# The addition before the second root, and the shift after it, moved from VectorE to GpSimd for batches 0 to 13

### Which function is being tuned?

```python
def _layernorm(x, axis=-1, eps=1e-05):
    m = jnp.mean(x, axis=axis, keepdims=True)
    v = jnp.var(x, axis=axis, keepdims=True)
    return (x - m) / jnp.sqrt(v + eps)

# x: (16, 112, 256), ctx_1024: (16, 375, 256)
# cross attention of _layernorm(x) over ctx
q = x_n @ Wq.T + bq ; k = ctx @ Wk.T + bk ; v = ctx @ Wv.T + bv
x = x + softmax(q @ k.T) @ v
# feed-forward: a second _layernorm, then one more inside, with gamma and beta
xn = (x_n - mu) * rsqrt(var + 1e-05) * gamma + beta
scale = max(|xn|) / 127                     # one maximum over all batches
xq = round(clip(xn / scale, -127, 127)) * scale
wq = alpha * sign(w) * (|w| > 0.7 * mean(|w|))
x = x + xq @ wq.T
```

### Which lines change?

For batches below 14, POOL itself waits for `mv2` (mean and variance), adds the constant, takes the root, and multiplies out the shift. Batch 14 keeps the order of before; batch 15 has no shift, and keeps its addition on DVE.

```diff
+    ROOTS_ON_POOL = 14
@@ POOL @@
             def root_x1(b):
                 if not 0 <= b < B:
                     return
+                if b < ROOTS_ON_POOL:
+                    pool.wait_ge(mv2_ready, b + 1)
+                    nc.gpsimd.tensor_scalar(ve2[:, b:b + 1], mv2[:, b, 1:2], EPS * EPS / (1.0 + EPS), None, ALU.add).then_inc(ve2_ready, 1)
                 pool.wait_ge(ve2_ready, b + 1)
                 nc.gpsimd.tensor_tensor(rstd2[:, b:b + 1], ve2[:, b:b + 1], minus_half[:, 0:1], ALU.pow).then_inc(rstd2_ready, 1)
+                if b < ROOTS_ON_POOL:
+                    pool.wait_ge(rstd2_ready, b + 1)
+                    nc.gpsimd.tensor_scalar(shift2[:, b:b + 1], mv2[:, b, 0:1], rstd2[:, b:b + 1], -1.0,
+                                            ALU.mult, ALU.mult).then_inc(shift2_ready, 1)
@@ DVE @@
                 nc.vector.bn_aggr(mv2[:, b, :], stats2[:, b, :]).then_inc(mv2_ready, 1)
+                if b < ROOTS_ON_POOL:
+                    return
                 dve.wait_ge(mv2_ready, b + 1)
                 nc.vector.tensor_scalar(ve2[:, b:b + 1], mv2[:, b, 1:2], EPS * EPS / (1.0 + EPS), None, ALU.add).then_inc(ve2_ready, 1)
             def shift(b):
-                if not 0 <= b < Z_ON_DVE:
+                if not ROOTS_ON_POOL <= b < Z_ON_DVE:
                     return
```

### What did one profiled run look like?

The page is one execution under the profiler, slowest core; times in us unless marked ns, Lnnn a source line. Parts: engine busy times, 40 slices in busy tenths (PEclk is TensorE's granted clock), DMA queues, the critical chain, the costliest instruction groups (busy, mean ns, idle before and its releaser), DMA issues.

```text
span 99.0 us, 2068 instructions
## 1 busy us (share of the span) xinstructions
PE 90.9 (92%) x648; PEld 82.7 (84%) x648; DVE 71.2 (72%) x237; ACT 61.2 (62%) x145; POOL 42.3 (43%) x62
## 2 busy tenths in 40 slices
PE   5999899999999999999999999999999999749910
PEld 5987679797989788979999999999999999527900
DVE  0436668297855886687899978759889777879940
ACT  5024247355766856799769879758857855539600
POOL 3220204054537174238958682915699752200000
PEclk9999999999999999999999999999999999999996
DMA  2999999999999999999938648232500000001895
GB/s 55 266 256 265 263 279 269 255 243 252 280 242 253 228 242 234 262 258 226 266 84 278 184 142 238 79 74 88 155 0 3 0 0 7 0 0 56 250 281 155
DMA packets 9610, 17.25 MB, mean 174 GB/s; under 512 B 1088, under 2 KB 5296, under 8 KB 9600
## 3 DMA queue, kind: packets, MB, share of 16 engines
q1 hardware_dynamic: 9600, 17.13, 66.8%
HBM read 15.29 MB, written 1.84 MB: 173 GB/s over the span
## 4 chain that ended last, share of the span: by engine, by line
PE 89%; DVE 3%; ACT 2%; issue 1%; DVEq 0%
PE ps_o L417 21%; PE ps_att L435 11%; PE ps_sc L392 10%; PE ps_sc L385 9%; PE ps_pt L402 6%; PE ps_q L356 5%; PE ps_xn L356 4%; PE ps_z L466 3%; PE ps_z L324 3%; PE ps_xn L340 3%; PE ps_q L367 1%; PE ps_xn L367 1%; PE ps_sc L483 1%; PE ps_sc L568 1%; PE ps_sc L493 1%
## 5 line engine op out<-in xcount | busy, mean ns | idle before, releaser
L417 PE MATMUL ps_o<-probs_t,ctx_sb 125*128 125x112 f32 x186 | 23.3, 274 | 0.0
L417 PEld LDWEIGHTS ps_o<-probs_t,ctx_sb 125*128 125x128 f32 x186 | 22.5, 192 | 0.1
L273 POOL TENSOR_TENSOR ctx_t_lo<-ctx_t_sb,ctx_t_hi 128x750 fp32r<-128x750 f32 x8 | 13.3, 1657 | 10.1 <-DVE neg_max L768 10.0
L263 POOL TENSOR_TENSOR x_sb<-x_sb,bv_all 112x256 f32<-112x256 f32 x16 | 11.6, 733 | 9.8 <-DVE neg_max L768 9.8
L768 DVE TENSOR_REDUCE neg_max<-ps_sc 112x1 f32<-112x375 f32 x16 | 8.7, 546 | 7.4 <-PE ps_sc L392 5.6
L613 ACT ACTIVATE probs<-ps_sc,neg_max 112x375 f32<-112x375 f32 x16 | 9.2, 573 | 7.3 <-DVE neg_max L768 7.2
L280 POOL TENSOR_TENSOR rstd<-ve,minus_half 112x1 f32<-112x1 f32 x16 | 9.0, 564 | 10.0 <-DVE ve L812 9.6
L249 POOL TENSOR_TENSOR rstd<-ve,minus_half 112x2 f32<-112x2 f32 (+1 forms) x9 | 6.6, 732 | 12.6 <-DVE ve L730 9.1
L392 PE MATMUL ps_sc<-ctx_t_sb,q_t 128*112 128x375 f32 x32 | 11.5, 480 | 0.0
L635 ACT ACTIVATE z<-x_sb,shift,rstd 112x256 f32<-112x256 f32 x15 | 9.1, 608 | 2.7 <-DVE shift L819 2.7
L628 ACT CAST o_hi<-ps_o 128x224 fp32r<-128x224 f32 x15 | 5.2, 345 | 5.7 <-PE ps_o L417 5.6
(11 more groups left out here) (166 smaller groups left out, 200.9 us busy)
## 6 DMA issues: line engine op xcount, KB each, us to landing
ctx_t_sb<-ctx_t SPq DMA_DIRECT2D x16, 375.0 KB, 9.3
ctx_sb<-ctx SPq DMA_DIRECT2D x16, 336.0 KB
out<-x_sb SPq DMA_DIRECT2D x7, 224.0 KB, 3.1
x_sb<-x SPq DMA_DIRECT2D x2, 448.0 KB, 13.7
x_sb<-x SPq DMA_DIRECT2D x3, 224.0 KB, 6.9
ctx_sb<-ctx SPq DMA_DIRECT2D x16, 39.0 KB
wqk_sb<-wqk SPq DMA_DIRECT2D x3, 128.0 KB, 2.5
wf_sb<-wvf SPq DMA_DIRECT2D x1, 258.0 KB, 15.2
```

What stands on the lines that cost most here:

```text
L263: nc.gpsimd.tensor_tensor(x1_sb[:, b, :], x_sb[:, b, :], bv_all[:, :], ALU.add).then_inc(xbv_ready, 1)
L273: nc.gpsimd.tensor_tensor(ctx_t_lo[:, b % 2, :, 0:SK], ctx_t_sb[:, b % RT, :].rearrange("p (k t) -> p k t", k=KD), ctx_t_hi[:, b % 2, :, 0 ...
L417: last = nc.tensor.matmul(to, ctx_sb[:, b % RC, j * D + m * P:j * D + (m + 1) * P], probs_t[:, b % 2, j * SQ:(j + 1) * SQ], start=(j == 0) ...
```

### How fast was the old version?

| what | value |
|---|---|
| median of 3 runs | 101.42 us (101.24 to 101.99) |
| the profiled execution | 100.94 us, its span 99.0 us |
| busy: PE, DVE, ACT, POOL | 90.9, 71.2, 61.2, 42.3 us |
| chain that ended last, by engine | PE 89%, DVE 3%, ACT 2% |
| DVE `ve2`, the addition (L812) | 16 times, mean 154 ns |
| DVE `shift2` (L819) | 15 times, mean 209 ns |
| POOL `rstd2`, the root (L280) | 16 times, mean 564 ns |

### Faster or slower?

The kernel now needs 1.1% more time.

The changed kernel took 102.75 us (101.91 to 105.68, 16 runs) against 101.44 us for the kernel before on the same chip (100.81 to 103.46, 16 runs). The ratio is 1.0113, with a 95% interval of 1.0084 to 1.0142, so about 1.1 us slower.

A forecast was written before the change was run, and what follows sets the result against it. The prediction took TensorE to bound the kernel wherever the change acts, so nothing is gained; POOL's lateness near the end was summed to 0.6 us: 101.4 + 0.6 = 102.0 us, range 101.2 to 103.1.

The forecast's parts named there:

- the mechanism that the sum was built on: Near the end POOL has no idle, so its extra work delays ScalarE's z, exponentials and the last residuals: 0.6 us.
- TensorE bounds the kernel up to its last turns: TensorE's matmuls form an unbroken chain up to about 83 us; taking 154 and 209 ns per batch from DVE removes nothing.
- the loss falls in the last turns: Until about 70 us POOL's idle time swallows the extra work; near the end it has none.
- The cost on POOL, 0.75 us more per batch: Two small POOL instructions at 0.25 us each plus waits between dependent ones: 0.5 to 1.0 us, taken as 0.75.
- the one pair in the trace: The only wait between dependent POOL instructions in the trace, 0.24 us, used to charge each moved instruction's wait.
- The failed step: POOL's last subtraction slips from 74.92 to about 75.7 us; batch 12's second root then starts about 0.8 us late.

### Why was the prediction right on the side and the range, and wrong on the cause?

The forecast was 102.0 us, 0.6 us slower, range 101.2 to 103.1. Measured: 102.75 us, ratio 1.0113 (1.0084 to 1.0142), about 1.1 us slower. "Within 1%" had the chance 0.64 and "slower by over 1%" 0.33; the ratio lies just over that bound, and its interval reaches to both sides of it. That the time fell into the range was luck: the mechanism that the sum was built on gave next to nothing, and another one, which the prediction did not have, gave the loss.

**The main cause.** In the changed kernel POOL's shift of batch 10 started 0.09 us ahead of DVE's signs of the weights, an instruction with two inputs of 512 elements in SBUF, and took 0.96 us in place of 0.27. It was the last link to ScalarE's z, and the exponentials stand behind z in ScalarE's order. From there on the last turns ran late: from the transposes of batch 11's probabilities to the rounding the kernel needs 24.21 us against 23.50. With the signs replaced by a one-input instruction of 0.68 us, and every moved instruction left on POOL, the shift took 0.27 us and the stretch 23.53 us. The replacement also writes less, but a shift beside a DVE instruction that writes 448 elements a row, with only one of its large inputs in SBUF, took 0.27 us as well. The Trainium skill, Advanced Engine Details and Errata, GPSIMD Details, states that the Pool engine shares a read and a write interface with DVE and conflicts with DVE instructions that have two SBUF inputs; by that sentence this is the conflict, and the traces agree, 0.96 against 0.27 us.

**That TensorE bounds the kernel up to its last turns, so that the 5 us of instructions taken from DVE buy nothing: right.** With ten batches moved (0 to 9) the stretch was 23.50 us, exactly that of before, and the ratio 1.0025 (0.9992 to 1.0057). With all fourteen moved, DVE was busy 3.8 us less in the changed kernel.

**That the loss falls in the last turns: right.** With batches 10 to 13 alone moved, the ratio was 1.0105 and the stretch 24.21 us, the whole loss seen in the traces.

**The cost on POOL, 0.75 us more per batch: near in size.** In the turn that takes the root of batch 11 the changed kernel takes 1.20 us from the start of the addition to the start of the bias addition (77.93 to 79.13 us); before, the root alone took 0.52 us (73.59 to 74.11). That is 0.68 us more. The two instructions cost what they had been charged (0.22 and 0.27 us for 0.25 each), the wait between two dependent ones about 0.09 us rather than the 0.24 us read from the one pair in the trace. The Trainium skill, Perfetto Trace Analysis, GPSIMD Engine Instruction, advises start-to-start spacing rather than durations for this engine; here the two moved instructions' durations make 0.49 us, and the spacing rose by 0.68.

**The failed step: that this cost, added to a POOL without idle at the end, makes POOL's last subtraction 0.75 us late and with it everything behind.** (The subtractions make the low parts of the transposed contexts, 1.65 us each.) That step was to give 0.6 us at the end. The prediction looked only at the last subtraction, at 74.92 us, which has no idle before it, and passed over the one ahead, at 71.80 us. POOL's rows in the kernel before:

```profile
71.80 1.65 POOL L273 TENSOR_TENSOR ctx_t_lo<-ctx_t_sb,ctx_t_hi 128x750 fp32r<-128x750 f32 x1 [0.80 <-DVE neg_max L768]
73.59 0.55 POOL L280 TENSOR_TENSOR rstd<-ve,minus_half 112x1 f32<-112x1 f32 x1
74.11 0.74 POOL L263 TENSOR_TENSOR x_sb<-x_sb,bv_all 112x256 f32<-112x256 f32 x1
```

That idle of 0.80 us, in which POOL waits for DVE, takes most of the extra work of two turns: with the signs replaced and all instructions moved, the last subtraction began 10.02 us into the stretch against 9.73 before, 0.29 us late rather than 0.75. The last exponentials began 0.46 us late, but the transposes that need them were not late at all (14.68 us into the stretch against 14.71), and the end lost 0.03 us. In the changed kernel the last subtraction began 10.70 us in, 0.97 us late, of which 0.68 us went with the held shift. The prediction did not see this conflict: the forecast of 0.6 us had the right sign, but by a mechanism that gave 0.03 us.

**What else turned up.** A shift on DVE behind a later root on POOL holds DVE's queue. With only batch 10's shift back on DVE, DVE waited 0.86 us for the root, its signs and the subtraction that waits for them came late, TensorE's weight load waited 0.38 us for that, and the stretch was 23.89 us. With the addition alone moved, for all fourteen batches, the stretch was 23.64 us.

**What stays open.** The traces locate 0.76 us (0.05 in the ten turns ahead of the stretch, 0.71 in it); the ratio says 0.85 to 1.4 us. So at least 0.09 us of the difference is in no stretch that was compared, and no run finds it. In every variant the ratio gives more than the stretch does: 0.25 us with batches 0 to 9 moved, where the stretch gives nothing, 0.33 against 0.03 us with the signs replaced. The part behind the stretch takes 10.2 to 10.9 us in the profiles, and 10.3 in that of the kernel before, so single profiles can't settle it. The causes above hold for the 0.71 us of the stretch.

### What carries over to other kernels?

Before moving a small instruction to POOL, list which DVE instructions with two SBUF inputs can run at that moment: one of them can stretch a 0.27 us instruction to 0.96 us, and if a third engine waits for it in order, the delay travels. Read the queue's idle over several turns, not ahead of one instruction: an idle of 0.80 us one subtraction earlier swallowed most of the work that was added. Where the bounding engine has no gaps, as here until the last turns, taking work from another engine buys nothing, and the engine that receives it can only add a delay.

### What did the runs show of the hardware?

A POOL instruction whose record starts 0.09 us ahead of DVE's two-input one was held all the same: it ended 0.13 us behind it in both profiles of the changed kernel, while DVE's own took 743 and 744 ns, against 744 in the kernel before. DVE paid nothing for the overlap; POOL paid 0.69 us. An overlap with POOL's last tenth of a microsecond cost nothing: in the kernel before, the bias addition of 70.27 us ran 0.08 us into the same signs and took its usual 0.73 us.
